# Four moves in the order of work of a decoder layer: unit 7's evacuations and logits, chunk 3's roots and rows, one query of unit 2

**Profiler page.** How to read it: one execution, slowest core, us unless ns; L and a number is a source line. 1 busy time by engine, 2 the same in 40 slices (tenths; PEclk the granted TensorE clock), 3 DMA queues, 4 the chain that set the end, 5 groups by cost and what they waited for, 6 DMA issues and landing times.

```text
span 595.6 us, 11035 instructions
## 1 busy us (share of the span) xinstructions
PE 570.6 (96%) x3625; PEld 435.1 (73%) x3625; DVE 441.6 (74%) x818; ACT 311.1 (52%) x984; POOL 231.7 (39%) x227
## 2 busy tenths in 40 slices
PE   4999999999999999999999999999999999999993
PEld 2556566788797978788787877878777777777772
DVE  3899999999795979949697599666575555555552
ACT  2533424368869795895968857615323232323220
POOL 1110110207581844386342862434264433343333
PEclk9999999999999999999999999999999999999998
DMA  8910004162650412315123247783544443433423
GB/s 304 350 70 1 1 1 162 52 213 96 252 188 25 150 66 85 137 63 190 61 86 129 71 136 206 267 314 89 162 107 80 63 64 57 68 63 65 65 34 35
DMA packets 36583, 68.91 MB, mean 116 GB/s; under 512 B 5152, under 2 KB 29440, under 8 KB 34048
## 3 DMA queue, kind: packets, MB, share of 16 engines
q1 hardware_dynamic: 28240, 58.13, 29.5%
q0 software_dynamic: 7152, 9.34, 9.4%
q10 hardware_dynamic: 1136, 0.73, 0.4%
HBM read 56.76 MB, written 15.38 MB: 121 GB/s over the span
## 4 chain that ended last, share of the span: by engine, by line
PE 49%; DVE 21%; issue 12%; DMA 9%; POOL 4%; ACT 2%; POOLq 1%; SPq 0%; DVEq 0%
DMA out_dram<-R 8%; PE pb L701 7%; DVE R L1030 6%; PE pb L470 6%; PE pb L570 6%; PE pb L605 6%; PE pb L520 5%; PE pb L536 4%; PE pb L487 4%; PE pb L721 3%; DVE R L1053 3%; PE pb L617 2%; DVE R L1008 2%; PE pb L540 1%; DVE R L1072 1%
## 5 line engine op out<-in xcount | busy, mean ns | idle before, releaser
L821 ACT ACTIVATE R<-R,mx 128x154 f32<-128x154 f32 x256 | 104.3, 414 | 0.0
L701 PE MATMUL pb<-R 128*128 x312 | 98.7, 459 | 0.0
L1591 POOL DMA_INDIRECT out_dram<-R x39 | 60.6, 1553 | 96.4 <-DMA out_dram<-R 63.1
L938 ACT ACTIVATE R<-R 128x352 f32<-128x352 f32 x39 | 19.4, 497 | 116.4 <-DVE R L1432 116.4
L701 PEld LDWEIGHTS pb<-R 128*128 128x128 f32 x312 | 56.2, 190 | 24.8
L470 PE MATMUL pb<-xnT,wq 128*128 128x256 f32 x256 | 58.0, 383 | 0.0
L721 PE MATMUL pb<-R 128*128 (+1 forms) x234 | 57.0, 380 | 0.0
L812 ACT ACTIVATE R<-pb,bq 128x256 f32<-128x256 f32 x64 | 30.1, 474 | 48.2 <-PE pb L470 48.2
L470 PEld LDWEIGHTS pb<-xnT,wq 128*128 128x128 f32 x256 | 47.8, 190 | 7.9 <-issue 1.2
L1505 POOL DMA_INDIRECT xs_dram<-xn,pos x32 | 32.2, 1005 | 50.5 <-DVE pos L1214 42.0
L833 ACT COPY R<-pb 128x512 f32<-128x512 f32 x80 | 40.8, 614 | 17.3 <-PE pb L520 17.2
(11 more groups left out here) (169 smaller groups left out, 1117.2 us busy)
## 6 DMA issues: line engine op xcount, KB each, us to landing
R<-in_fside_dram SPq DMA_DIRECT2D x16, 1232.0 KB, 5.6
R<-in_L_ffn_w_dram SPq DMA_DIRECT2D x16, 352.0 KB, 4.9
R<-xs_dram SPq DMA_DIRECT2D x39, 129.0 KB, 2.1
R<-in_mask_dram SPq DMA_DIRECT2D x16, 308.0 KB, 2.9
KV<-in_ebias_dram SPq DMA_DIRECT2D x2, 1440.0 KB, 10.4
out_dram<-x SPq DMA_DIRECT2D x4, 512.0 KB, 3.7
R<-in_L_ffn_w_dram SPq DMA_DIRECT2D x8, 256.0 KB, 4.3
out_dram<-in_x_dram SPq DMA_DIRECT2D x1, 1920.0 KB, 10.7
```

What stands on the lines that cost most here:

```text
L701: ins = e.matmul(pb[:, u.i, 0:F], xsT[:, s % 2, k, :], ew13[:, bass.ds(w_reg[s] * 1408 + q * 704 + k * F, F)], start=(k == 0), stop=(k == 1))
L821: ins = e.activation(att[t % 3][:, h, :], att[t % 3][:, h, :], ACT.Exp, bias=mx[:, a4, 1, h:h + 1], accum_out=mx[:, a4, 2, h:h + 1])
L1591: e.indirect_dma_start(out=out, out_offset=bass.IndirectOffsetOnAxis(ap=xsl[:, s % NR, D:D + 1].bitcast(U32), axis=0), in_=sY[:, s % 4, :] ...
```

**Starting point.**

| | us |
|---|---|
| median of 3 runs | 597.67 |
| lowest, highest | 595.5, 597.82 |
| the profiled execution, its time | 597.44 |
| the profiled execution, its span | 595.6 |
| TensorE busy in the span | 570.6 (96%) |
| VectorE busy | 441.6 (74%) |
| ScalarE busy | 311.1 (52%) |
| GpSimd busy | 231.7 (39%) |

**Task.**

```python
x = x + linear_attention(layernorm(x))           # running sums with decay, per head
x = x + cross_attention(layernorm(x), ctx)       # 16 heads:
    # att = softmax(where(mask, -inf, (q @ k.T / 8) * fside)); out = (att @ v) @ Wo + bo
h = layernorm(x)
scores = softmax(h @ gate_w.T); idx = top_k(scores + gate_b, 2)
x = x + sum_of_2(scores[idx] * expert[idx](h)) + shared_expert(h)
# expert(h) = silu((h @ w1 + b1) * (h @ w3 + b3)) @ w2 + b2
```

**Modification.** In the last pass of the main loop (unit 7), VectorE evacuates the first product of unit 6 before tile 14's maxima instead of after them, and the second product, with the gate's logits, before tile 15's maxima. In the first pass, one of the eight queries of unit 2 moves behind the first five turns of unit 0's weights, on TensorE and on ScalarE. At the end, VectorE's half of chunk 3's normalising moves ahead of seven small steps that finish the early slot table, and GpSimd computes chunk 3's roots after three of chunk 2's first four scatters instead of after all four.

```diff
--- before.py
+++ after.py
@@ -542,12 +542,14 @@
                         if r % 2:
                             ins.then_inc(full[u.i], 1)
 
-            def values(u8, between, amid=None):
+            def values(u8, between, amid=None, turning=None):
                 for n in range(3):
                     d = bank["con", B - 1, n]
                     w.wait_ge(free[d.i], d.drained)
                 for k in range(5):
                     weights_turned(u8, 0, k)
+                if turning is not None:
+                    turning()
                 for k in range(3):
                     weights_turned(u8, 1, k)
                 product(u8, 0)
@@ -650,11 +652,14 @@
             for u8 in range(1, NU):
                 gating = (u8 - 3) // 2 if u8 >= 3 and u8 % 2 else None
                 scores(u8)
-                if u8 < 7:
+                if u8 == 1:
+                    queries(2, range(7))
+                elif u8 < 7:
                     queries(u8 + 1)
                 else:
                     shared_out(*FILL[6])
-                values(u8 - 1, BETWEEN.get(u8), (lambda: place(u8 // 2 - 2)) if u8 in (4, 6) else None)
+                values(u8 - 1, BETWEEN.get(u8), (lambda: place(u8 // 2 - 2)) if u8 in (4, 6) else None,
+                       (lambda: queries(2, range(7, 8))) if u8 == 1 else None)
                 if u8 - 1 in FILL and u8 < 7:
                     shared_out(*FILL[u8 - 1])
                 if gating is not None:
@@ -795,7 +800,7 @@
                     e.activation(tmp[:, 0:512], pb[:, u.i, :], ACT.Exp)
                     e.activation(tmp[:, 512:1024], pb[:, u.i, :], ACT.Relu).then_inc(free[u.i], 1)
 
-            def queries(u8):
+            def queries(u8, js=range(8)):
                 w.wait_ge(bq.sem, bq[0])
                 if u8 == 1:
                     w.wait_ge(qks.sem, qks[3, 1])
@@ -806,7 +811,7 @@
                         for r in range(2):
                             d = bank["s", t, 2, r]
                             w.wait_ge(full[d.i], d.filled)
-                for j in range(8):
+                for j in js:
                     u = bank["q", u8, j]
                     w.wait_ge(full[u.i], u.filled)
                     e.activation(qTs[u8][:, j, :], pb[:, u.i, 0:256], ACT.Identity, bias=bq8[:, j:j + 1],
@@ -895,8 +900,10 @@
                 t0, t1 = 2 * u8, 2 * u8 + 1
                 gating = u8 >= 3 and u8 % 2
                 if u8 < 7:
-                    queries(u8 + 1)
+                    queries(u8 + 1, range(7 if u8 == 1 else 8))
                 evacuate(u8 - 1, 0, 0, 5)
+                if u8 == 1:
+                    queries(2, range(7, 8))
                 evacuate(u8 - 1, 1, 0, 3)
                 if u8 in BETWEEN:
                     normalise(*BETWEEN[u8])
@@ -1313,18 +1320,21 @@
                 if u8 == 7:
                     shared_out(*FILL[6])
                 mask(t0, (0, H))
-                top(t0, (0, H))
                 if u8 == 7:
                     product(6, 0)
+                top(t0, (0, H))
                 mask(t1, (0, H))
                 if u8 < 7:
                     product(u8 - 1, 0)
                 if u8 in (4, 6):
                     place(u8 // 2 - 2)
-                top(t1, (0, H))
+                if u8 < 7:
+                    top(t1, (0, H))
                 product(u8 - 1, 1)
                 if gating is not None:
                     logits(gating)
+                if u8 == 7:
+                    top(t1, (0, H))
                 if u8 == 7:
                     shared_held(2, 0)
                 total(t0)
@@ -1359,6 +1369,7 @@
                 attended(7, (q,))
                 stats(3, 3, 2 + q, 3 + q)
             shared_out(2, 0)
+            normalise(3, 3)
             step(e.tensor_scalar, end[:, :], end[:, :], float(NA), None, ALU.min)
             step(e.tensor_copy, early[:, 0:1], end[:, 0:1])
             step(e.tensor_tensor, early[:, 1:NE], end[:, 1:NE], end[:, 0:NE - 1], ALU.subtract)
@@ -1368,7 +1379,6 @@
             w.wait_ge(chain.sem, chain.count)
             e.tensor_copy(sei[:, :, 0:NA], seA).then_inc(*slots.next("early"))
 
-            normalise(3, 3)
             shared_out(2, 1)
             logits(3)
             gate(3, lambda: shared_act(3, 0))
@@ -1562,9 +1572,10 @@
             scale(15)
             w.wait_ge(placed.sem, placed[2])
             w.wait_ge(to_xs, 128 * 2)
-            for i in range(4):
+            for i in range(3):
                 scatter_rows(2, 0, i)
             rooting(3, 3)
+            scatter_rows(2, 0, 3)
             second_weights(2)
             for i in range(4):
                 scatter_rows(2, 1, i)
```

**Outcome.** New time over old: 0.9962, so close to no change.

| | before | after |
|---|---|---|
| median of 20 runs, us | 597.47 | 595.28 |
| lowest, highest, us | 595.2, 597.86 | 593.15, 596.57 |
| span of the profiled execution, us | 595.6 | 593.4 |
| TensorE busy in the span, us | 570.6 | 570.5 |

The ratio is 0.9962, 95% interval 0.9953 to 0.9972: about 2.3 us faster by the ratio, 2.2 us by the medians. TensorE does the same work (570.5 us busy after 570.6); its waits changed.

The account below looks back on a forecast made before the run. TensorE was taken to set the pace, broken by short waits for VectorE and GpSimd. Gains of 0.9 (unit 7) + 0.0 (query) + 0.9 (chunk 3) - 0.1 (reads) = 1.7 us took 597.67 to 596.0 us, range 593.8 to 598.0.

Parts of the forecast that it names:

- the term that it sized too small: Unit 7's evacuations: about 2.3 us of TensorE waits vanish, 1.0 us is left after GpSimd's scaling, put at 0.9 us.
- a gain ahead of the slots reaches the end in full: After the change 39 expert slots follow at one pace each, so what their start gains, the end gains.
- unit 7's two waits vanish: Unit 7: TensorE's waits for the first evacuation (1.47 us) and the logits (1.01 us) both go, about 2.3 us.
- GpSimd's scaling of tile 15 takes a part of it back: Unit 7: the scaling's first half is ready at about 378.5, TensorE asks at 377.2; 1.0 of 2.3 us is left.
- the delay of VectorE's chain to that scaling: Unit 7: maxima, held gate, exponentials and GpSimd's scaling of tile 15 come some 0.5 us later.
- the query is worth nothing: First pass: the second half's turns start at 149.41 as GpSimd's scaling ends; TensorE only reorders its work, 0.0 us.
- chunk 3's rows come 0.9 us earlier: Chunk 3: VectorE's normalising could start at about 399.65 instead of 400.62, so TensorE's turns come 0.9 us earlier.
- the reads move to 411.1 and cost 0.1 to 0.2 us: Before the first slot: fourth scatter starts some 2.4 us later, reads move from 409.59 to about 411.1; 0.1 to 0.2 us off.

**Why the prediction was right, and the term that it sized too small.**

Forecast was 596.0 us, 1.7 us less (0.9 from unit 7, 0.9 from chunk 3, 0.1 taken off for later reads); measured were 595.28 us, 2.2 to 2.3 us less. (The forecast counted from 597.67 us, the median of three runs; twenty gave 597.47 us.) The main cause is two waits of TensorE for VectorE in unit 7: with those two moves alone every later start of TensorE came 1.28 us earlier (594.64 against 597.2 us, ratio 0.9976, interval 0.9959 to 0.9992). Second is the start of chunk 3's rows: with chunk 3's two moves alone the last product came 0.90 us earlier (595.32 against 597.2 us, ratio 0.9983, interval 0.997 to 0.9997).

- **That a gain ahead of the slots reaches the end in full: right.** With the whole change TensorE's turns of the first slot, and its last product 168 us later, were both 2.16 us earlier.
- **That unit 7's two waits vanish: right.** They were 1.47 and 1.01 us, and neither is in the trace after the change. The forecast put the two at about 2.3 us; TensorE came to its first turn of unit 7 2.62 us earlier (376.70 after 379.32).
- **That GpSimd's scaling of tile 15 takes a part of it back: right in kind, too large in size.** The forecast had the scaling start 0.5 us later and left 0.9 us; it started at 375.46 after 375.53, and 1.28 us were left. The step that failed is the delay of VectorE's chain to that scaling. Tile 15's maxima did end later, by 1.8 us (365.71 after 363.89) where the forecast had 0.5, and the part of the shared expert's gate that VectorE takes up behind them (`shared_held` in the diff) started 0.4 us later (365.62 after 365.21). But before the change VectorE had stood 0.40 us in that part, waiting for TensorE's third block of the shared expert, and after it TensorE was ahead and the block was ready. The rows before:

```profile
367.51 0.48 DVE L1243 TENSOR_SCALAR wout<-pb,b 96x256 f32<-96x256 f32 x1 [0.40 <-PE pb L605]
...
369.24 0.23 ACT L838 ACTIVATE lg<-lg 128x32 f32<-128x32 f32 x1 [3.65 <-DVE lg L1170]
```

and after:

```profile
367.45 0.47 DVE L1250 TENSOR_SCALAR wout<-pb,b 96x256 f32<-96x256 f32 x1
...
369.17 0.23 ACT L843 ACTIVATE lg<-lg 128x32 f32<-128x32 f32 x1 [2.51 <-DVE lg L1177]
```

So VectorE was level again by the end of that part. The gate's exponential on ScalarE (`lg`), behind which all but two of tile 15's exponentials stand, waited for VectorE in both kernels and started at 369.17 after 369.24. That is why the scaling did not move. TensorE had run its first turn by 376.97 and waited 0.93 us, until 377.90, for the scaling's first half. What the forecast did not count is the second half, which ended at 380.21: it held TensorE's turns up by another 0.2 us, and without it, by an estimate from these traces, 1.5 us would have been left (the turn that waited started at 377.90 after 379.43).
- **That the query is worth nothing: right.** The turns of unit 0 that wait for the end of GpSimd's scaling started at 149.40 after 149.41; TensorE only did its other work in another order. Unit 7's moves and chunk 3's, each measured alone, make 1.28 + 0.90 = 2.18 us, and the whole change 2.16, so nothing is left over for the query. GpSimd was the limit there: its small scaling piece of 128x208, 0.54 us elsewhere, took 3.02 us beside VectorE's mask operation (3.41 us). The Trainium skill, "GPSIMD Engine Reference", section "1. Specifications", says that GpSimd shares its SBUF interfaces with VectorE and is contended by VectorE's instructions with two SBUF inputs; the mask operation has two, and the trace agrees with its 3.02 for 0.54 us.
- **That chunk 3's rows come 0.9 us earlier: right, and it takes both moves.** With both of chunk 3's moves alone TensorE's turns of these rows came 0.94 us earlier. With the rows alone ahead of the small steps and the roots left behind, it was 0.52 us: VectorE's half no longer ran last, but both halves waited for the roots.
- **That the reads move to 411.1 and cost 0.1 to 0.2 us: wrong.** They started at 409.32, 0.27 us earlier than before, since the fourth scatter, issued 1.0 us later, landed 0.2 us earlier: 3.1 us after its start, where it had taken 4.4. What sets that time is not settled: with unit 7's two moves alone, where the scatters follow one another as before, the fourth took 5.9 us to land. The rows were not waited for. With chunk 3's two moves alone the reads did come 0.9 us later, counted from the start of the shared expert's output in unit 7, and that cost nothing either.

That unit 7's two moves need each other was not part of the forecast. With the first evacuation alone moved, the kernel was slower (one run, 599.71 us; the last product 2.25 us later): VectorE brought tile 15's maxima, the second evacuation and the logits in the old order but 0.6 us later, and TensorE's wait for the logits grew from 1.01 to 3.11 us.

**What to carry to other kernels.**

Where one engine's order of work holds up two things, move both ahead of what nobody is yet waiting for: of two waits in a row, removing the first alone can make the second longer than both were. Before counting a removed wait in full, look for the next engine that the freed one will meet (here GpSimd's scaling, 1.28 of 2.62 us left); and before counting a delay in full, look for a wait in the delayed chain that the gain itself removes.

**What the runs showed of the hardware that was not expected.**

- After the 3.1 us in which TensorE had almost nothing to do (with the first evacuation alone moved), its granted clock was 0.50, 1.2 GHz, from 368 to 370 us, and 1.00 again from 371 us; its 40 matmuls from 366.11 us on took 10.7 us, before the change 9.0, so that cost 1.7 us. Before the change, with waits of 1.47 and 1.01 us in the same place, the granted clock was 1.00 throughout. The Trainium skill, "TensorE: Matmul & The Clock Gate", section "Part 1: The HAM clock gate", says that TensorE's clock is halved when it has had too little to do; the 0.50 agrees.
- In the traces of unit 7's moves alone and of chunk 3's moves alone, the first four matmuls of the first projection took 1.97 us on the chain of waits, in the other four 3.50 to 3.77 us (3.77 before the change), at a granted clock that reads 1.00 in all; that is most of the 2.1 us by which later starts differ. What makes it one or the other was not settled.
